# Loading a factor by heads, scores ahead of a product in one group, and the ball's scales a group sooner

## The edit

The one load of 1/(1-|q|^2) per group becomes four, one for each head, each waiting only for that head's r of the group before, with a semaphore for each head. In the groups with g = 3 TensorE makes the scores of head 1 before the first half of the product with V. In the groups with g = 2 it turns 1/(1-|q|^2) before the second half of the product, and ScalarE copies it one log sooner. The first four instructions of the projection to the ball (`ball_scales`) go from g = 1 to g = 0.

```diff
--- before.py
+++ after.py
@@ -228,7 +228,7 @@
         names = """w_loaded wscaled curv_chain roots_set ident_ready signs branch_known least_ready least_turned least_found least_spread guarded rows_spread
             x_loaded xt_ps xt_ev qkvb_ps qkvb_ev xres_ready ysq_ready m_ready n0_ready newton sn_ready th_ready
             ball_chain floored yhat_ready yhsq_ready scal_ready vp_ready rb_ready split_chain qk_ready
-            turned_0 turned_1 rq_ps rq_ev rq_stored rq_loaded score_ps r_done u_done v_done roots_done added_0 added_1 added_2 added_3 ln_done e_done pv_done first_root vg_ready ot_ev o_ps o_ev
+            turned_0 turned_1 rq_ps rq_ev rq_stored rq_loaded_0 rq_loaded_1 rq_loaded_2 rq_loaded_3 score_ps r_done u_done v_done roots_done added_0 added_1 added_2 added_3 ln_done e_done pv_done first_root vg_ready ot_ev o_ps o_ev
             rz_done on_ready ont_ps ont_ev wo_ps ya_done bna_done mva_ready rsta rsta_ready y1_ready y1t_ps y1t_ev
             up_ps gate_ps silu_done gate_tanh passed h_ready down_ps yb_done bnb_done mvb_ready rstb rstb_ready x1_ready stored setup_small
             l_on l_ont_ps l_ont_ev l_wo_ps l_sum l_stat l_var l_root l_inv l_y1 l_kept l_y1t_ps l_y1t_ev
@@ -358,35 +358,44 @@
                 need(sp, "rq_ev", b + 1, alone=True)
                 sp.dma_start(rq_rows[b].rearrange("h (t q) -> (h t) q", t=QT), RQT[:]).then_inc(S["rq_stored"], 16)
 
-            def load_rq(n):
+            def load_rq(n, j):
 
                 need(sp, "rq_stored", batch_count(n) * 4, alone=True)
-                need(sp, "r_done", 4 * n, alone=True)
-                rows = rq_rows[n // QT][ds((n % QT) * GH, GH), :].rearrange("a q -> (a q)")
-                sp.dma_start(RAS[:].rearrange("p a q -> p (a q)"), rows.partition_broadcast(P)).then_inc(S["rq_loaded"], 16)
+                need(sp, "r_done", 4 * n - 3 + j, alone=True)
+                row = rq_rows[n // QT][(n % QT) * GH + j, :]
+                sp.dma_start(RAS[:, j, :], row.partition_broadcast(P)).then_inc(S[f"rq_loaded_{j}"], 16)
 
             def prologue(sp):
                 store_rq(0)
-                load_rq(0)
+                for j in range(GH):
+                    load_rq(0, j)
                 sp.wait_ge(S["rows_spread"], 1)
                 turn_pair(0, 0)
                 turn_pair(0, 1)
                 turn_pair(1, 0)
-                load_rq(1)
+                for j in range(GH):
+                    load_rq(1, j)
 
             def body(sp, i, has, g, pre, proj):
                 if has(1):
                     turn_pair(i + 1, 1)
                 if proj and g in (0, 2, 3):
                     load_x(i + (8, 0, 7, 7)[g])
-                if g == 2 and pre:
-                    store_rq((i - g) // QT + 1)
+                late = g == 2 and pre
+                if has(2) and not late:
+                    load_rq(i + 2, 0)
                 if has(2):
                     turn_pair(i + 2, 0)
+                if late:
+                    store_rq((i - g) // QT + 1)
+                    load_rq(i + 2, 0)
+                if has(2):
+                    load_rq(i + 2, 1)
+                    load_rq(i + 2, 2)
                 if g == 3 and proj:
                     load_x(i + 8)
                 if has(2):
-                    load_rq(i + 2)
+                    load_rq(i + 2, 3)
 
             segments(sp, prologue, body, lambda sp: None, lambda sp: None)
 
@@ -554,14 +563,16 @@
                     turn_y1(i - 6)
                     ffn_up(i - 6, evacuated)
                     ffn_gate(i - 6)
+                if has(1) and g == 3:
+                    scores(i + 1, 1)
                 if has(-1):
                     weigh(i - 1, 0)
-                if has(1):
+                if has(1) and g != 3:
                     scores(i + 1, 1)
+                if g == 2 and pre:
+                    turn_rq((i - g) // QT + 1, i - 1 if has(-2) else 0)
                 if has(-1):
                     weigh(i - 1, 1)
-                if g == 2 and pre:
-                    turn_rq((i - g) // QT + 1, i - 1 if has(-2) else 0)
                 if g == 3 and proj:
                     turn_x(i + 7, gated)
                 if has(1):
@@ -872,7 +883,7 @@
                 for j in range(GH):
                     if has(0):
                         head_log(i, j)
-                    if j == 2 and g == 2 and pre:
+                    if j == 1 and g == 2 and pre:
                         keep_rq((i - g) // QT + 1)
 
             def last_root(count):
@@ -1259,7 +1270,7 @@
                 link(nc.vector.tensor_tensor(NR[:, 0, :], NR[:, 0, :], NR[:, 1, :], ALU.add))
                 nc.vector.tensor_scalar(NR[:, 1, :], NR[:, 0, :], HALFC, None, ALU.mult).then_inc(S["sn_ready"], 1)
 
-            def project_to_ball(b, before):
+            def ball_scales(b):
 
                 base = [b * 7]
 
@@ -1277,6 +1288,9 @@
                 q = NR[:, 0, 0:NH * QT].rearrange("p (h t e) -> p h t e", t=QT, e=2)
                 link(nc.vector.tensor_tensor(q, q, RAD2.rearrange("p (h e) -> p h e", e=2).unsqueeze(2).to_broadcast([P, NH // 2, QT, 2]),
                                              ALU.mult))
+
+            def project_to_ball(b, before):
+
                 need(dve, "split_chain", b * 7)
                 nc.vector.tensor_tensor(YH[:].rearrange("p (m d) -> p m d", d=HD),
                                         YP[:, 0:NH, :, :].rearrange("p h t (e d) -> p (h t e) d", d=HD),
@@ -1319,7 +1333,7 @@
             def head_r(n, g, j):
 
                 pair = 2 * g + j // 2
-                dve.wait_ge(S["rq_loaded"], 16 * n + 16)
+                dve.wait_ge(S[f"rq_loaded_{j}"], 16 * n + 16)
                 if j == 0:
                     need(dve, "rb_ready", n - g + QT)
 
@@ -1475,6 +1489,7 @@
 
                 batch_squares(0)
                 norm_newton(0)
+                ball_scales(0)
                 project_to_ball(0, None)
                 square_yhat(0)
                 ball_norms(0)
@@ -1516,6 +1531,8 @@
                     head_u(i + 1, 1)
                 if has(-6):
                     finish_silu(i - 6)
+                if g == 0 and pre:
+                    ball_scales(b)
                 if has(1):
                     front(2)
                     head_u(i + 1, 2)
```

## What the kernel has to compute

```python
q = _hyperbolic_project(q, curvature)      # x * tanh(sqrt_c |x|) / (sqrt_c |x| + EPS)
k = _hyperbolic_project(k, curvature)
v = _hyperbolic_project(v, curvature)
q = q * sigmoid(radial_weights)
...
dist2 = q_norm2 + k_norm2_t - 2.0 * qk
denom = jnp.maximum((1.0 - q_norm2) * (1.0 - k_norm2_t), EPS)
cosh_arg = jnp.maximum(1.0 + 2.0 * dist2 / denom, 1.0 + EPS)
scores = -(jnp.arccosh(cosh_arg) / (sqrt_c + EPS)) / math.sqrt(HEAD_DIM)
attn = jax.nn.softmax(scores, axis=-1)
out = jnp.einsum('bhls,bhsd->bhld', attn, v)
```

## Baseline

| | us |
|---|---|
| median of 3 runs (1673.08 to 1681.53) | 1679.31 |
| profiled execution | 1676.69 |
| span of its profile | 1674.9 |
| busy: PE, DVE, ACT, POOL | 1097.2, 1299.8, 1149.0, 472.3 |

### One profiled run, no edit

The page is one execution under the profiler, slowest core; times in us unless marked ns, Lnnn a source line. Parts: engine busy times, 40 slices in busy tenths (PEclk is TensorE's granted clock), DMA queues, the critical chain, the costliest instruction groups (busy, mean ns, idle before and its releaser), DMA issues. The chain is left out here.

```text
span 1674.9 us, 12901 instructions
## 1 busy us (share of the span) xinstructions
PE 1097.2 (66%) x3638; PEld 478.0 (29%) x3638; DVE 1299.8 (78%) x2234; ACT 1149.0 (69%) x876; POOL 472.3 (28%) x460
## 2 busy tenths in 40 slices
PE   2245556666657766776676657665218988889897
PEld 1001112222223222222222222223114453454544
DVE  5887779899889899899989977834776868878611
ACT  1499989899999999999999999982103333233221
POOL 3224223214114114212411310101553534524400
PEclk8566676667666766666676667676658989999999
DMA  1678897887889779878897888670000000000000
GB/s 42 163 160 198 176 185 170 187 178 161 184 177 189 159 174 190 182 155 177 181 188 152 189 182 179 138 183 0 0 0 1 0 0 13 0 13 0 1 13 13
DMA packets 107077, 194.96 MB, mean 116 GB/s; under 512 B 74080, under 2 KB 85088, under 8 KB 86496
## 3 DMA queue, kind: packets, MB, share of 16 engines
q0 software_dynamic: 18432, 134.23, 39.2%
q1 hardware_dynamic: 88544, 59.55, 15.3%
HBM read 40.39 MB, written 2.36 MB: 26 GB/s over the span
## 5 line engine op out<-in xcount | busy, mean ns | idle before, releaser
L1348 DVE SCALAR_TENSOR_TENSOR u<-scores,u 128x1024 f32<-128x1024 f32 x256 | 301.2, 1218 | 60.6 <-PE scores L442 58.1
L454 PE MATMUL bc_pv<-w,v_group 128*9 128x512 f32 x1024 | 265.8, 668 | 56.4 <-ACT w L807 56.4
L1329 DVE TENSOR_SCALAR u<-recip_q_bc,recip_k 128x512 f32<-128x512 f32 x512 | 218.5, 489 | 37.1 <-DMA v<-u 31.0
L442 PE MATMUL scores<-op_qk 64*128 64x512 bf16 x512 | 184.2, 479 | 95.0 <-DVE u L1348 84.8
L807 ACT ACTIVATE w<-w,curvature_sb 128x2048 f32<-128x2048 f32 x128 | 245.8, 1991 | 0.4
L801 ACT ACTIVATE w<-v 128x2048 f32<-128x2048 f32 x128 | 234.9, 1899 | 1.2 <-DMA v<-u 0.8
L676 PE MATMUL scores<-u,qk_rows 128*128 128x512 f32 x512 | 221.5, 594 | 0.0
L1069 POOL DMA_DIRECT2D v<-u x128 | 113.1, 902 | 295.0 <-ACT u L782 223.1
L1357 DVE SCALAR_TENSOR_TENSOR v<-u 128x2048 f32<-128x2048 f32 x64 | 155.9, 2440 | 0.0
L785 ACT ACTIVATE v<-v 128x2048 f32<-128x2048 f32 x64 | 120.2, 1900 | 32.2 <-DVE v L1357 32.2
L676 PEld LDWEIGHTS scores<-u,qk_rows 128*128 128x128 f32 x512 | 97.9, 191 | 124.3 <-issue 122.7
(11 more groups left out here) (268 smaller groups left out, 1892.0 us busy)
## 6 DMA issues: line engine op xcount, KB each, us to landing
v<-u POOLq DMA_DIRECT2D x128, 1024.0 KB, 10.4
recip_q_bc<-recip_q_rows SPq DMA_DIRECT2D x32, 1024.0 KB, 5.4
op_qk<-qk_rows SPq DMA_TRANSPOSE x128, 4.7
qk_rows<-in_h SPq DMA_DIRECT2D x2, 1024.0 KB
out_x<-x_res SPq DMA_DIRECT2D x8, 256.0 KB, 2.2
x_in<-in_x SPq DMA_DIRECT2D x24, 64.0 KB, 3.4
qk_rows<-in_w SPq DMA_DIRECT2D x3, 256.0 KB
u<-in_x SPq DMA_DIRECT2D x8, 64.0 KB, 2.1
```

Of the source, the lines that this page charges most:

```text
L442: ins = nc.tensor.matmul(SC[half][:, c, :], OP[64 * e:64 * e + 64, p, 1, kt * P:(kt + 1) * P], OP[64 * e:64 * e + 64, p, 0, :], start=True ...
L454: ins = nc.tensor.matmul(BCPV[32 * j:32 * j + HD + 1, :], VG[:, kt, j, :], W[:, j, kt * SEQ:(kt + 1) * SEQ], start=(kt == 0), stop=(kt == ...
L1329: ins = nc.vector.tensor_scalar(U[:, j, kt * SEQ:(kt + 1) * SEQ], RAS[:, j, :], rb, 1.0 / EPS, ALU.mult, ALU.min)
L1348: nc.vector.scalar_tensor_tensor(u, SC[half][:].rearrange("p a b -> p (a b)"), 0.0, u, ALU.max, ALU.mult).then_inc(S["u_done"], 1)
```

## A guess before measuring

ScalarE was taken to set the pace, with only its idle time, about 9 us of a 133.5 us batch, winnable. Gains of 5 and 3 to 8 us, less 1 to 4, gave about 7 us: 1673 us, between 1659 and 1685.

## Timing with the edit

Run time went up by 1.2%.

The changed kernel took 1699.99 us, the median of 4 runs (1690.79 to 1705.65), against 1677.32 us of the kernel before: a ratio of 1.0123, 95% interval 1.0088 to 1.0158. It is 1.2% slower. The profiled execution took 1690.79 us with a span of 1689.0 us, 14.1 us more than before; it is the fastest of the four, so the trace shows less of the loss than the median does.

The account below looks back on a forecast made before the run.

Parts of the forecast that it names:

- the ball's scales: Projection's first four instructions, g = 1 to g = 0: 2.4 us leave one group, cost 1.9 us in another; net 0.3 us won.
- The strongest way to the other side: Small loads fall into the accumulating transfers' flight, landing 0.5 us later per group: 1690 us; slower by over 0.5% had 0.13.
- Loads by heads: Quarter loads finish before the accumulating transfers: 28 groups x 0.1 to 0.3 us, 3 to 8 us, less 1 to 4 us.
- Scores of head 1 ahead: At g = 3, scores before the product with V: head 2's u starts sooner, 0.4 us won; logs 1.0 us later, absorbed.
- moved wait: VectorE's 3.85 us wait for head 1's scores, behind 4.82 us of products, mostly moves rather than vanishes.
- The sum: 7 batches x (0.4 + 0.3) = 5 us, plus 3 to 8 us, less 1 to 4 us: about 7 us of 1679.3.

## Review

### Why the prediction was wrong

It forecast 1673 us, and the kernel took 1699.99 us, against 1677.32 us of the kernel before. The main cause is one step that the prediction priced at a small win: the first four instructions of the projection to the ball, moved a group sooner, delay a DMA load and two DMA transposes into the path of an accumulating transfer.

- **The step that failed: the ball's scales, "net 0.3 us won" a batch.** The prediction priced 2.4 us of extra VectorE work in the turn g = 0 only by the v's at its end. That price was right: ScalarE waits 1.9 us for v in such a turn (1.21 and 0.69 us). But the work stands ahead of the last two r's, and the last r releases the last load of 1/(1-|q|^2), behind which the transposes stand in the same queue. The load and the first transpose left 1.54 and 1.17 us before the first accumulating transfer of the next roots instead of 3.89 and 3.51 us. That transfer then took 12.6 to 15.7 us to land in five batches, against 6.9 to 9.7 us before, and VectorE's next r, the turned y, the gates, the product and the logs waited for it. The interval from ScalarE's first root of that group to its first root of the next grew from 32.3 to 35.7 us, 27 us over 8 batches; with the four instructions behind the last r it is 33.4 us, so about 19 us of the 27 hang on the late transfer and the rest on the late v's. The late transfer is the main cause, shown three ways: the move alone, on the kernel before, cost 63 us (1741.97 against 1678.75 us), with that transfer landing in 18.4 to 24.1 us in five batches; the whole change with the same four instructions placed behind the last r took 1671.86 us; and with only the last load held back until the transfer had landed the changed kernel took 1675.82 us.

- **The strongest way to the other side** named nearly this mechanism, small loads that fall into the flight of the accumulating transfers and make them land 0.5 us later, but it blamed the split and spread it over every group. The split was innocent: alone, with the earlier turn and copy of 1/(1-|q|^2), it took 1672.91 us against 1678.75 us. It even softened the blow, since with 1 MB instead of 256 KB in front of the transposes the transfer took 18.4 to 24.1 us.

- **Loads by heads: right in sign, and the waits named did shrink.** Forecast were 3 to 8 us less 1 to 4 us for smaller transfers; alone, with the earlier turn and copy, they brought 5.8 us. ScalarE's wait for the product fell from 39.1 to 32.9 us and VectorE's for the accumulating transfers from 31.0 to 26.3 us. The Trainium skill, "DMA: Bandwidth & Descriptors", section "Rules for kernel authors", advises to coalesce many small transfers into one large one. Here the measurement decides for four of 256 KB: the last load of a group was issued 3.9 us ahead of the accumulating transfer like the one of 1 MB, but in the same batch it landed 0.7 us before that transfer's issue, the one of 1 MB 1.4 us after it.

- **Scores of head 1 ahead: moved wait, right; 0.4 us won a batch, wrong.** Alone it took 1678.98 us against 1678.75 us. The prediction let the logs start 1.0 us later. But ahead of the product the four score matmuls took 1.88 us at a granted clock of 0.50, not the 1.03 us that they took behind it at 1.00, and the first half of the product took 5.6 instead of 4.9 us: counted from the end of the gates' matmuls, the logs start 7.4 us on instead of 4.9 us, and they waited 3.71 us instead of 1.90 us. That lateness used up the wait for v that it should have hidden in: the interval behind won 1.9 us (34.1 to 32.2 us), its own lost 1.8 us (33.1 to 34.9 us).

- **What the ball's move could bring at best.** The kernel with the scales behind the last r (all of the change otherwise) took 1671.86 us and the load by heads alone 1672.91 us. So the move and the scores together are worth about 1 us, within the spread of the runs. Between these two traces, in the intervals that the order of the scores does not touch, the group that takes the scales over is 1.8 us longer (31.6 to 33.4 us), close to the 1.9 us forecast, and the one that gives them up is only 1.1 us shorter (33.1 to 32.1 us) where 2.2 us were forecast: even well placed, the move is no win.

- **The sum.** The middles of its terms give 8 us rather than the stated 7 us, which changes nothing in the outcome.

### What to carry to other kernels

Before work is moved into a slot on an engine, list what the instructions behind it release, DMA issues above all, and how far ahead of the next critical transfer these leave; here the first transpose had 3.5 us and the move took 2.3 us of it. Where the edge lies was not measured; in groups with g = 2 of the kernel before, with the load 2.8 us and the transposes 2.4 and 1.2 us ahead, the transfer landed in 8.5 to 8.8 us. The same four instructions behind the last release made the kernel no slower than without the move (1671.86 and 1672.91 us). Look at the time to landing by its place in the period and not at its median over the kernel: 10.4 to 12.2 us looked like general congestion, and it was the transfers of one group in four, of which the first went from 8.0 to 12.9 us while in the other three it stayed at 7.3 to 8.3 us.

### What was not expected of the hardware

- A load of 256 KB issued 1.54 us ahead of an accumulating transfer of 1 MB from GpSimd, with two DMA transposes behind it in its queue (1.17 us ahead and 0.07 us after), raises the time to landing of that transfer from 6.9 to 9.7 us to 12.6 to 15.7 us; with a load of 1 MB it took 18.4 to 24.1 us. Meanwhile the DMA engines move 105 GB/s where they move 209 GB/s otherwise, and the longest packets of GpSimd's queue take 5.8 to 9.2 us, against at most 1.1 us without the collision. The Trainium skill, "DMA: Bandwidth & Descriptors", section "Issuing engines are not separate DMA queues", says that transfers run on the same 16 DMA engines and interleave whatever engine started them; the trace agrees in that a load and transposes from SyncE slow a transfer from GpSimd, but sharing alone would keep the sum of the bytes, and here the rate of all together halves.
- Either partner alone is harmless at about this distance: the load 1.54 us ahead with the transposes held back, 6.8 to 7.3 us; the transposes 1.29 and 0.05 us ahead with the load held back, 7.1 to 8.3 us. Whether the load collides itself or only delays the transposes stays open.
- Transposes issued in the middle of several accumulating transfers stretched them to 21 to 25 us in two of eight batches and not in the other six, with no load right in front of them. What tips it, and what inside the DMA engines stalls, stays open.
